# An adaLN block on one core: the residual inside the output sums, the feed-forward preparation inside the last attention steps, the bias as a product

### What does this kernel compute?

```python
mod = silu(c) @ wmod                       # sa, ca, ga, sb, cb, gb for each of 4 batch entries
ga, gb = sign(g) * max(|g|, 0.25)          # so a gate is never near zero
h = layernorm(x) * (1 + ca) + sa           # x: (4, 512, 512)
x = x + ga * attention(h)                  # 32 query heads, 8 key heads, head size 128, window 128, rotary
h = layernorm(x) * (1 + cb) + sb
x = x + gb * (h @ W_base.T + b_base + expert_part(h))   # 8 experts of rank 16, the best 2 of a softmax router
```

### What does the change do?

- `acc` is no longer zeroed. In the first group of each half, VectorE multiplies the reloaded x by the inverse gates, so that `acc` starts as x / ga and the sums are added to it. Before the second layer norm one product with ga gives `x + ga * attention`. VectorE does it for entries 0 and 1 in the group before the last, for 2 and 3 in the last step and just after it. GpSimd's two passes and the buffer `xr` go.
- A spare PSUM bank (`p_t[:, 1, :]`) takes, in spots between attention parts, the inverse gates, the rows of entries 2 and 3, the gates and the feed-forward weights. The weights and gb are turned in the first step of the last group.
- The statistics and square roots of entries 0 and 1 are made in the last two groups. Batch 0's normalised rows, transposes, split, logits, routing and first base product lie inside the last step.
- `h2` is double, over `hT[1]` and `q2[0]`. The bias is a row product (ones x bias rows) at the end of each output tile: 16 more 128x512 products, without gb * bias and its sum on GpSimd.
- The four feed-forward batches are unrolled and reordered: logits of the next batch come right after the expert products of this one. The last batch's final sum is on VectorE. Three more groups of the attention loops are unrolled.

```diff
+SPARE_SPOTS = {("first0", 0, 0, 1): "i0", ("first0", 1, 0, 1): "i1", ("first1", 0, 0, 1): "i2", ("first1", 1, 0, 1): "i3",
+               ("pre", 0, 0, 1): "a0", ("pre", 1, 0, 1): "a1",
+               ("last", 0, 0, 0): "W0", ("last", 0, 0, 1): "W1", ("last", 0, 1, 0): "W2", ("last", 0, 1, 1): "W3",
+               ("last", 0, 2, 0): "b0", ("last", 0, 2, 1): "b1", ("last", 0, 3, 0): "b2", ("last", 0, 3, 1): "b3",
+               ("last", 1, 0, 0): "A", ("last", 1, 0, 1): "R", ("last", 1, 1, 0): "LB", ("last", 1, 1, 1): "a2",
+               ("last", 1, 2, 0): "a3"}
...
                         def gap(i):
                             if idle:
-                                for block in tail(i // 2, i % 2):
-                                    turn_weights(block)
+                                if i in (2, 3):
+                                    turn_x1(0, range(2 * i - 4, 2 * i - 2))
+                                if i in (4, 5):
+                                    logits_and_a(0, range(2 * i - 8, 2 * i - 6))
+                                if i == 7:
+                                    base(0, 0)
                                 return
...
+                    pe.matmul(p_y[t], ones, b_rows, start=False, stop=True).then_inc(y_ready, 1)
...
+                for b in range(B):
+                    last = b == B - 1
+                    if b > 0:
+                        base(b, 0)
+                    base(b, 1)
+                    if not last:
+                        turn_x1(b + 1, range(2))
+                    turn_v(b)
+                    if last:
+                        lora(b, 0)
+                        lora(b, 1)
+                    base(b, 2)
+                    if not last:
+                        turn_x1(b + 1, range(2, KT))
+                    else:
+                        lora(b, 2)
+                    base(b, 3)
+                    for t in range(QB) if not last else (3,):
+                        lora(b, t)
+                    if not last:
+                        logits_and_a(b + 1)
...
+                def gate_rows(name, b, r, ready):
+
+                    t = b * QB + r
+                    if r == 0:
+                        dve.wait_ge(spare_turned, spare_at(name))
+                    if name[0] == "i" and r == 0:
+                        dve.wait_ge(x_loaded[b], 32)
+                    nc.vector.tensor_tensor(acc[:, t, :], spare, acc[:, t, :], ALU.mult).then_inc(ready, 1)
+                    if r == QB - 1:
+                        dve.wait_ge(ready, t + 1)
+                        dve.sem_inc(spare_freed, 1)
...
+                dve.wait_ge(acc_added, NG * PAIR * QB + 1)
+                scale_x1(3)
+                stats_of(PAIR * QB, TILES, x1=True)
+                for b in range(B):
+                    if b > 0:
+                        route(b)
+                    turned_v_lo(b)
+                    if b == 0:
+                        aggregate(PAIR * QB, TILES, x1=True)
+                        rsqrt(PAIR * QB, TILES)
+                        offsets(PAIR * QB, TILES, nmr_ready)
+                    if b < B - 1:
                         rows2_lo(b + 1)
                     for t in range(QB):
                         scale_y(b, t)
...
-                def residual(b):
-
-                    gate_there(f"ga{b}")
-                    pool.wait_ge(x_loaded[b], 32)
-                    for t in range(QB):
-                        i = b * QB + t
-                        nc.gpsimd.tensor_tensor(acc[:, i, :], acc[:, i, :], ga_bc[:, b, :], ALU.mult).then_inc(attention_scaled, 1)
-                    for t in range(QB):
-                        i = b * QB + t
-                        pool.wait_ge(attention_scaled, i + 1)
-                        nc.gpsimd.tensor_tensor(acc[:, i, :], acc[:, i, :], xr[:, i, :], ALU.add).then_inc(x1_ready, 1)
```

More of the change, by code:

```diff
@@ L192, in program @@
         lane = sb("lane", [P, QB, NE])
-        ring = [ps(f"ring{i}", [P, 512]) for i in range(2)]
+        rings = ps("rings", [P, 2, 512])
+        ring = [rings[:, i, :] for i in range(2)]
         p_s = ps("p_s", [P, GQ, 2 * P])
@@ L243, in rows_at, with spare_at @@
             return b * (KT + len(PROJ))
[L245 to L259, removed]
+        def spare_at(name):
+            return SPARE.index(name) + 1
         def slot(G, b, r):
@@ L291, in groups @@
         def groups(eng, emit):
[L292 to L302, removed]
+            emit(0, 0, "first0")
+            with eng.Fori(1, HKV - 2) as G:
+                emit(G, 0, "")
+            emit(HKV - 2, 0, "norm")
+            emit(HKV - 1, 0, "ln")
+            emit(HKV, 1, "first1")
+            with eng.Fori(HKV + 1, NG - 2) as G:
+                emit(G, 1, "")
+            emit(NG - 2, 1, "pre")
+            emit(NG - 1, 1, "last")
         def split_pieces(half):
@@ L342, in reload_x, with group @@
                 def reload_x(b):
[L343 to L348, removed]
+                    sp.dma_start(acc[:, b * QB:(b + 1) * QB, :], x_rows[:, b * QB:(b + 1) * QB, :]).then_inc(x_loaded[b], 16)
+                for b in range(PAIR):
+                    sp.wait_ge(proj_ready, rows_at(b) + KT)
+                    reload_x(b)
+                def group(G, half, kind):
+                    sp.wait_ge(w_split, G * PIECES + QKV_PIECES)
+                    if kind == "last":
                         sp.dma_start(w_nat[:, :, :], w_base.rearrange("(t p) d -> p t d", p=P)).then_inc(w2_loaded, 16)
@@ L430, in project @@
                         lhs = wq_s[w][:, k, h * HD:(h + 1) * HD]
-                    if first and i == 0 and term == 1:
-                        pe.wait_ge(h_done, k + 1)
+                    if rows is not None and i == 0 and term == 1:
+                        pe.wait_ge(h_done, rows + (k + 1))
                     mm = pe.matmul(dst[:, :], lhs, hT[b_next][rhs][:, k, :], start=(at == 0), stop=(at == MM - 1))
@@ L484, in _ @@
                     n = KT + m // MM
-                    project(m, 0, ring[n % 2], n, 0, first=True)
+                    project(m, 0, ring[n % 2], n, 0, rows=0)
                 pe.wait_ge(wm2_loaded, 64)
@@ L507, in _, with turn_spare @@
                 pe.wait_ge(mod2_copied, 3)
-                pe.wait_ge(h_done, PAIR * KT)
-                def group(G, half, norm=False, ln=False, last=False):
+                def turn_spare(name):
+                    at = spare_at(name)
+                    if at > 1:
+                        pe.wait_ge(spare_freed, at - 1)
+                    if name == "i0":
+                        pe.wait_ge(gates_ready, 2)
+                    if name[0] in "iab":
+                        source = ginv if name[0] == "i" else gates[:, int(name[0] == "b"), :, :]
+                        for t in range(KT):
+                            column = source[:, t, int(name[1]):int(name[1]) + 1]
+                            mm = pe.transpose(spare[:, t * P:(t + 1) * P], column.to_broadcast([P, P]), ident)
+                    elif name[0] == "L" and name != "LB":
+                        b, k = int(name[1]), int(name[2])
+                        pe.wait_ge(x_normed, QB * (b + 1))
+                        for t in range(QB):
+                            mm = pe.transpose(spare[:, t * P:(t + 1) * P], acc[:, b * QB + t, k * P:(k + 1) * P], ident)
+                    else:
+                        pe.wait_ge(w2_loaded, 16 * (3 + KT))
+                        for t in range(KT):
+                            o = t * P
+                            if name == "A":
+                                mm = pe.transpose(spare[:, o:o + P], a_nat[:, o:o + P], ident)
+                            elif name == "R":
+                                mm = pe.transpose(spare[:, t * NE:(t + 1) * NE], r_nat[:, o:o + P], ident[0:NE, 0:NE])
+                            elif name == "LB":
+                                mm = pe.transpose(spare[:, o:o + P], wv_in[:, t, :], ident)
+                            else:
+                                k = int(name[1])
+                                mm = pe.transpose(spare[:, o:o + P], w_nat[:, t, k * P:(k + 1) * P], ident)
+                    mm.then_inc(spare_turned, 1)
@@ L511, in group, with spot @@
+                def group(G, half, kind):
+                    last = kind == "last"
                     for b in range(PAIR):
-                        past = past_ln(G, half, b, ln)
                         idle = last and b == 1
-                        if ln and b == 1:
-                            pe.wait_ge(h_done, 3 * KT)
-                        n = ring_at(G, b, "VT", ln, past)
+                        rows = {("first0", 0): KT, ("ln", 1): 2 * KT, ("first1", 0): 3 * KT}.get((kind, b))
+                        def spot(r, part):
+                            name = SPARE_SPOTS.get((kind, b, r, part))
+                            if name is not None:
+                                turn_spare(name)
+                        n = ring_at(G, b, "VT")
```

(152 more changed lines are left out.)

590 lines of the change are left out of this document (264 added, 326 removed).

### Where does the old version spend its time?

The page is one execution under the profiler, slowest core; times in us unless marked ns, Lnnn a source line. Parts: engine busy times, 40 slices in busy tenths (PEclk is TensorE's granted clock), DMA queues, the critical chain, the costliest instruction groups (busy, mean ns, idle before and its releaser), DMA issues.

```text
span 1521.7 us, 23205 instructions
## 1 busy us (share of the span) xinstructions
PE 1439.1 (95%) x7332; PEld 1186.7 (78%) x7332; DVE 1073.1 (71%) x1762; ACT 803.4 (53%) x2122; POOL 816.8 (54%) x701
## 2 busy tenths in 40 slices
PE   6899999999999998999999999999999999986777
PEld 4688888888888887878888888888888888864666
DVE  6677767766776778777676767776776677777674
ACT  3555556555555555565555555555555555544221
POOL 4655545555564554476554555554655555457354
PEclk9999999999999999999999999999999999998799
DMA  9201010101010010101010010101010101110011
GB/s 350 91 1 42 28 41 28 41 28 41 28 41 28 7 62 1 42 29 42 29 42 28 18 51 0 41 28 41 28 41 28 41 28 42 56 63 1 0 55 56
DMA packets 48817, 64.17 MB, mean 42 GB/s; under 512 B 5756, under 2 KB 22268, under 8 KB 48776
## 3 DMA queue, kind: packets, MB, share of 16 engines
q1 hardware_dynamic: 48776, 63.67, 12.7%
HBM read 59.47 MB, written 4.19 MB: 42 GB/s over the span
## 4 chain that ended last, share of the span: by engine, by line
PE 68%; DVE 11%; issue 7%; ACT 6%; POOL 6%; DMA 1%; DVEq 0%; POOLq 0%; SPq 0%; ACTq 0%
PE ring L433 25%; PE p_w L571 18%; PE p_s L440 11%; PE p_o L550 4%; POOL kT_lo L1319 3%; PE p_o L559 3%; ACT p_s L699 3%; PE p_t L471 3%; POOL swap L1315 3%; DVE p_s L985 2%; DVE nmax L987 2%; ACT swap L686 1%; ACT swap L685 1%; PE p_o L639 1%; PE ring L520 1%
## 5 line engine op out<-in xcount | busy, mean ns | idle before, releaser
L433 PE MATMUL ring<-hT,wq_s_hi 128*128 128x512 f32 x1024 | 324.3, 393 | 2.8 <-DVE rot L971 1.8
L1315 POOL TENSOR_TENSOR swap<-swap,tab 128x512 f32<-128x512 f32 x129 | 167.2, 1296 | 254.3 <-ACT swap L686 254.3
L699 ACT ACTIVATE p_s<-p_s,nmax 128x128 f32<-128x128 f32 x512 | 174.3, 341 | 175.7 <-DVE nmax L987 175.7
L976 DVE TENSOR_TENSOR rot<-rot,swap 128x512 f32<-128x512 f32 x160 | 180.5, 1128 | 69.9 <-POOL swap L1315 64.7
L433 PEld LDWEIGHTS ring<-hT,wq_s_hi 128*128 128x128 f32 x1024 | 189.5, 190 | 39.2 <-DVE rot L971 2.2
L571 PE MATMUL p_w<-wo_s_hi,oT_hi 128*128 128x512 f32 x512 | 213.1, 416 | 6.0 <-DVE oT_lo L1037 3.9
L571 PE MATMUL p_w<-wo_s_hi,oT_lo 128*128 128x512 f32 x512 | 201.6, 394 | 0.0
L571 PE MATMUL p_w<-wo_s_lo,oT_hi 128*128 128x512 f32 x512 | 200.7, 392 | 0.0
L433 PE MATMUL ring<-hT,wq_s_lo 128*128 128x512 f32 x512 | 200.4, 391 | 0.0
L690 ACT CAST q_hi<-rot 128x512 fp32r<-128x512 f32 x128 | 79.6, 622 | 198.2 <-DVE rot L976 197.5
L1333 POOL TENSOR_TENSOR wo_s_lo<-wo_in,wo_s_hi 128x512 fp32r<-128x512 f32 x64 | 81.2, 1290 | 158.8 <-ACT wo_s_hi L693 158.8
(11 more groups left out here) (218 smaller groups left out, 3341.3 us busy)
## 6 DMA issues: line engine op xcount, KB each, us to landing
wq_in<-in_L_attn_wq SPq DMA_DIRECT2D x16, 1024.0 KB, 5.6
wo_in<-in_L_attn_wo SPq DMA_DIRECT2D x16, 1024.0 KB, 5.2
wm<-in_L_wmod SPq DMA_DIRECT2D x6, 1024.0 KB, 13.6
acc<-in_L_attn_x SPq DMA_DIRECT2D x4, 1024.0 KB, 13.1
wk_in<-in_L_attn_wk SPq DMA_DIRECT2D x16, 256.0 KB, 5.9
wv_in<-in_L_attn_wv SPq DMA_DIRECT2D x16, 256.0 KB, 6.4
xr<-in_L_attn_x SPq DMA_DIRECT2D x4, 1024.0 KB, 6.6
out<-rot SPq DMA_DIRECT2D x8, 256.0 KB, 2.0
```

What stands on the lines that cost most here:

```text
L433: mm = pe.matmul(dst[:, :], lhs, hT[b_next][rhs][:, k, :], start=(at == 0), stop=(at == MM - 1))
L699: nc.scalar.activation(p_s[:, h, 0:P], p_s[:, h, 0:P], ACT.Exp, bias=nmax[:, h:h + 1], accum_out=rsum[:, h:h + 1]).then_inc(exped, 1)
L976: nc.vector.tensor_tensor(rot[par][:, :], rot[par][:, :], swap[par][:, :], ALU.add).then_inc(rope_sum, 1)
L1315: nc.gpsimd.tensor_tensor(swap[par][:, :], swap[par][:, :], sin, ALU.mult).then_inc(sin_done, 1)
```

### How fast was the old version?

| what | value |
|---|---|
| time, median of 3 (range) | 1527.44 us (1524.56 to 1528.04) |
| the profiled execution | 1523.49 us, span 1521.7 us |
| busy: PE / DVE / ACT / POOL | 1439.1 (95%) / 1073.1 (71%) / 803.4 (53%) / 816.8 (54%) us |
| PE, busy tenths, the 40 slices | 6899999999999998999999999999999999986777 |
| 12 base products into `p_w` from 1430.59 us (L639) | 2.72 us |
| 6 expert products from 1512.54 us (L644) | 1.36 us |
| one DVE sum of 128x512 into `acc` at 1398.77 us (L1023) | 0.69 us |
| one `bn_stats` group of 4 tiles (L1202) at 1399.37 us | 2.46 us |
| last step begins (transposes of `vT`, L520) | 1350.7 us |

### What did the forecast say?

TensorE was taken to bound the kernel until the last step begins at 1350.7 us, and waits from there to 1521.7 us; 50 us gained less 12 lost left about 38, giving 1489 us, range 1473 to 1504 us.

### Did it help?

Change in run time: -2.8%.

The changed kernel took 1483.18 us (median of 4, 1480.88 to 1484.78) where the kernel before took 1526.0 us beside it. The ratio is 0.9718, with a 95% interval of 0.9697 to 0.9739: about 43 us, 2.8%, faster. The profiled execution took 1482.14 us with a span of 1480.4 us. One execution of the kernel without the bias products, further down, took 2004 us at a granted clock of 0.66 and is left out of its time and ratio.

The account below looks back on a forecast made before the run.

Parts of the forecast that it names:

- a gain of 50 us from the last step on: From the last attention step to the kernel's end: all gains together were put at about 50 us.
- a cost of 12 us ahead of it: Steps without TensorE gaps and loaded VectorE groups: turned blocks 7 us and VectorE's added work 5 us.
- the stretch before the first base product: Between last output product and first base product: batch 0's preparation leaves it, saving about 26 us.
- an earlier end of the last step: Last step: with GpSimd silent, VectorE's chain of row blocks should end it about 8 us sooner.
- a base product moved in: Last step: one base product moves in, adding 2.7 us.
- 13 for the batches: Feed-forward batches: from 26.0 to 21.5 us, 4 to 5 us less for each of three, about 13 us.
- 2 for the last sum: End of the last feed-forward batch: its last sum on VectorE gives 2 us.
- Seventeen turned blocks: Steps where TensorE has no gap: some 17 turned blocks at 0.4 us each cost 7 us.
- VectorE's load: First, last but one and last groups: gate products, statistics, weight splits and square roots on VectorE cost 5 us.
- The way to the other side: Eight steps lose 5 us each to VectorE and the spare bank, routing delays the last output sum: 1530 us; slower 0.02.
- The bias products: Feed-forward batches: their cost was counted within the batches' about 20.5 us of TensorE work each.

### Why the prediction came out right, and where its terms did not

The main cause. The kernel became 43 us faster because TensorE stopped waiting for VectorE behind the last attention output: that stretch went from 123.0 to 80.7 us, of which TensorE's idle time lost 27.3 us (33.4 to 6.1). The larger part is that GpSimd no longer streams 512-column sums and products from SBUF while VectorE runs chains of tiny operations. With those GpSimd passes cut to one column, and nothing moved, the kernel before took 1495.5 us, 32 us less. With dummy passes of that kind put back into the changed kernel it took 1504.1 us, 21 us more. The smaller part is where the work stands: the first batch's preparation inside the last attention step, and the new order of the batches. With that preparation put back behind the last output product, the changed kernel took 1495.7 us, 12 us more, 3 of which are a wait that the order I chose for that run added.

The two causes are not independent, so no single split of the 43 us is right. Silencing GpSimd gave 32 us in the old order and 21 us in the new one. The new placement and order gave 22 us beside GpSimd's stream (1526 to 1504.1 us) and 12 us without it (1495.5 to 1483.2 us). Each shields TensorE from part of what the other removes. The dummy passes are not quite those of the kernel before: the first sixteen took 23.5 us, and the sixteen that they stand for took 19.6, so the 21 us may be a little high and the 22 us a little low.

The prediction was 1489 us (1473 to 1504); measured were 1483.2 us. It was made of a gain of 50 us from the last step on and a cost of 12 us ahead of it; the traces give 45.3 and 4.0. The 50 us are a slip of addition. The terms named for it (26 us for the stretch before the first base product, 8 for an earlier end of the last step, less 2.7 for a base product moved in, 13 for the batches, 2 for the last sum) add up to 46.3, which the traces bear out. With 46 the forecast would have been 1493 us, since the cost was put 8 us too high. That the slip took back half of that error is luck. Point by point:

- The stretch before the first base product goes: 26 us. Right in size: 26.4 us became nothing. The prediction had TensorE do only the logits there; it also made the last gate rows and the first batch's transposes, up to 1404.0 us. It named the square roots slowed by GpSimd (1.18 us an operation for 0.17), but as a feature of a stretch that vanishes. It was more: with GpSimd's passes cut and no work moved, the stretch shrank to 10.6 us (the logits 6.7 us after the last output product, and 3.97 us long).
- The feed-forward batches go from 26.0 to 21.5 us, 13 us in all. About right: from the logits of one batch to those of the next it was 26.0 and 26.9 us, and became 21.1 and 20.5 us; 2.4 us more came between the first base product and the second batch's logits, where a base product had moved out. TensorE's work was counted rightly, 20.5 us a batch with the bias. What had kept the old batches longer was not the order. In the old order, with GpSimd's sums cut, the batches followed each other in 20.7 us. Routing beside the sums took 10.3 us (from 1446.9 to 1457.2 us in the kernel before) and 5.2 us where GpSimd was silent. TensorE stood 3.7 us a batch for it, and the twelve products behind the wait took 4.3 and 4.9 us for 2.8. The reordering as such is worth 1.1 us a batch (20.7 and 19.6 us, both without bias products), and the bias products take 0.9 of it.
- The last step ends 8 us sooner, for GpSimd is silent, and takes in a base product of 2.7 us. Mis-sized: the last step went from 48.0 to 45.0 us, so 3.0 us in place of 5.3. The step is a chain of row blocks through four engines. It has two waits of its own for the weight and gate blocks that are still turned (transposed through TensorE and a spare PSUM bank) there, 2.0 us for one split and 1.3 us for the router's block, and 1.4 us ahead of the base product. Twelve output products behind the router's block took 4.8 us, where twelve take 2.8 elsewhere in the step. With all of the first batch's work taken out of it the step took 43.1 us (1353.6 to 1396.7 us), so even then it was only 4.9 us shorter than before, not 8.
- Seventeen turned blocks cost 7 us and VectorE's load 5 us. Mis-sized; this is the step that missed most. The net cost ahead of the last step was 4.0 us. The last group's first step alone cost 7.0 us: 8 blocks of 0.36 us are 2.9, and in two waits (2.2 and 1.5 us) TensorE stood 3.7 us for the split that frees the one spare bank. The rest of the second half cost 2.2 us: four more blocks are 1.4 of it, and the inverse gates and gate products on VectorE at most the rest, since VectorE has 12 us to spare in a step of 41 us. And two things that the prediction left out gave 5.5 us back: the start, where the scores of the first step come ahead of the turned rows (3.3 us), and the steps in which statistics and rows of entries 2 and 3 are made, where the rows no longer take the two banks of the projections (2.2 us). For the causes of these two the trace alone speaks; no run isolates them. The way to the other side that the prediction named, 5 us lost in each of eight steps, came true in one step only, the last group's first.
- The last sum on VectorE gives 2 us. From the first expert product of the last tile (1514.42 us before, 1475.33 us after) to the end of the span are 7.3 and 5.1 us: 2.2 us, right.
- The bias products were counted at 0.9 us a batch. Without them the changed kernel took 1481.9 us, by the ratios 2.4 us less with intervals that overlap, where TensorE's share is 3.6 us; by the traces the rest is waited away.

On why small operations take so long beside GpSimd: in the kernel before, a VectorE operation on 4 columns took 1.18 us while GpSimd's passes took 1.23 us each, and 0.17 us when GpSimd was silent; the time is that of GpSimd's pass, not of the operation. The Trainium skill, page "SBUF — State Buffer", section "SBUF: two separate sides", says that VectorE and GpSimd share a pair of ports as an exclusive lock, held for a whole instruction, against VectorE operations in a two-port mode or with two SBUF inputs. The traces agree: beside the dummy passes two-operand SBUF products were slowed (5.77 us for four, not 2.50), while statistics with one SBUF input (4.83 us for eight, 4.84 without the stream) and differences that read PSUM (0.67 us) were not. The one-input scalings among the square root's operations took 1.19 us too; by that rule they would have to run in the two-port mode, which no row shows.

### What carries over to other kernels?

Before moving a stretch of small dependent operations, look at what GpSimd does beside it: a chain of thirteen operations cost 15.4 us beside GpSimd's stream and 2.8 us without it, and taking that stream off GpSimd was worth more (32 us in the old order, 21 in the new) than placing the work elsewhere (22 us beside the stream, 12 without). Test the two apart by cutting the passes to one column, which leaves the order as it is, and by putting dummy passes into the changed kernel, as the two answers need not agree. Where TensorE has no gap, price a block by the wait for the buffer that takes it, not by its matmuls alone: one spare bank that goes through two engines cost more (3.7 us) than the eight blocks in it (2.9 us). And add up the named terms once more before the forecast.

### What did the runs show of the hardware?

- In the kernel before, a reciprocal on 4 columns, with one SBUF input, took 0.18 us in the middle of GpSimd's stream, when a scaling on 4 columns close by, also with one SBUF input, took 0.76 us. So not every small operation waited; whether the kind of operation or its moment decides, no run tells.
- In the kernel with dummy passes slow and quick operations alternate, 1.25 and 0.17 us, as if one waited for GpSimd's pass to end and the next got in before GpSimd's next pass. GpSimd was slowed as well: its sixteen passes took 1.47 us each, where passes of that kind took 1.23 us in the kernel before. There all thirteen operations were slow (0.78 to 1.19 us). What makes the difference stays open.
- The granted clock was 0.68 between 1395 and 1425 us before, after a wait of 14.1 us, and 0.98 in the same stretch with GpSimd's passes cut. The same 32 logits products took 6.93 us and 3.97 us. Over all that follows the last output product TensorE was busy for 89.59 us at a granted clock of 0.88, and with the passes cut for 82.32 us at 0.98, with 461 and 460 matmul records. So the waits were paid twice, as 22.2 us of idle time and again as 7.3 us of slower matmuls.
